# One kernel, four layers: how the maxima are placed, and how the exponentials of wide key tiles are cut

**Trace summary.** How to read it: one execution, slowest core, us unless ns; L and a number is a source line. 1 busy time by engine, 2 the same in 40 slices (tenths; PEclk the granted TensorE clock), 3 DMA queues, 4 the chain that set the end, 5 groups by cost and what they waited for, 6 DMA issues and landing times.

```text
span 1579.5 us, 23766 instructions
## 1 busy us (share of the span) xinstructions
PE 1446.4 (92%) x7759; PEld 1062.9 (67%) x7759; DVE 699.3 (44%) x2450; ACT 451.0 (29%) x765; POOL 445.7 (28%) x533
## 2 busy tenths in 40 slices
PE   7999999899999999897887989898888798899998
PEld 4666655567777776555555656566666588899998
DVE  5643346333333333346676677677658211400000
ACT  1211111012111111114555455454435421122111
POOL 1100000153222221513344343343212333334342
PEclk9998999999999999998998899998898799999999
DMA  9300100011122121224344443434431477799996
GB/s 336 99 27 27 40 0 1 14 57 61 61 62 64 63 61 49 71 77 141 89 122 149 118 137 102 122 112 144 125 97 57 160 248 250 254 333 347 335 347 226
DMA packets 89094, 204.81 MB, mean 130 GB/s; under 512 B 11629, under 2 KB 45551, under 8 KB 78992
## 3 DMA queue, kind: packets, MB, share of 16 engines
q1 hardware_dynamic: 72512, 167.99, 31.9%
q0 software_dynamic: 12096, 32.13, 7.0%
q10 hardware_dynamic: 4368, 3.17, 0.7%
HBM read 151.48 MB, written 52.17 MB: 129 GB/s over the span
## 4 chain that ended last, share of the span: by engine, by line
PE 79%; DMA 8%; DVE 5%; ACT 4%; issue 3%; ACTq 1%; POOL 0%; DVEq 0%; POOLq 0%
PE psum L731 11%; PE psum L613 9%; PE psum L901 8%; PE psum L911 8%; DMA qT<-max_T 7%; PE psum L710 6%; PE psum L624 5%; PE psum L804 5%; PE psum L779 5%; PE psum L757 3%; ACT arena L1133 3%; PE psum L857 2%; PE psum L828 2%; PE psum L530 2%; PE psum L837 2%
## 5 line engine op out<-in xcount | busy, mean ns | idle before, releaser
L1729 DVE CUSTOM_DVE_ANT_0 work<-psum,mask 128x384 bf16<-128x384 f32 (+1 forms) x512 | 232.2, 485 | 152.5 <-PE psum L757 150.4
L1133 ACT ACTIVATE arena<-psum 128x512 f32<-128x512 f32 (+1 forms) x256 | 179.3, 703 | 254.1 <-PE psum L779 250.5
L779 PE MATMUL psum<-qT,kz 100*128 100x384 f32 (+1 forms) x512 | 137.5, 354 | 65.4 <-DMA qT<-max_T 44.4
L731 PE MATMUL psum<-arena,work 128*128 x568 | 185.0, 468 | 3.0 <-ACT work L1048 2.5
L757 PE MATMUL psum<-kz,qT 96*128 96x384 f32 (+1 forms) x512 | 173.9, 412 | 11.0 <-DVE small L1729 10.3
L1805 POOL DMA_INDIRECT work<-normed,token_of x71 | 67.5, 951 | 350.5 <-PE psum L692 208.8
L613 PE MATMUL psum<-arena 128*128 128x512 f32 x320 | 153.3, 625 | 0.0
L901 PE MATMUL psum<-arena 128*128 128x128 f32 x1248 | 150.8, 281 | 1.0 <-issue 1.0
L779 PEld LDWEIGHTS psum<-qT,kz 100*128 100x128 f32 x512 | 90.8, 212 | 87.0 <-DMA qT<-max_T 47.5
L901 PEld LDWEIGHTS psum<-arena 128*128 128x128 f32 x1248 | 147.7, 198 | 1.3 <-issue 1.3
L911 PE MATMUL psum<-arena 128*128 128x256 f32 x624 | 141.4, 380 | 1.1 <-DMA arena<-in_w 1.1
(11 more groups left out here) (220 smaller groups left out, 2005.8 us busy)
## 6 DMA issues: line engine op xcount, KB each, us to landing
arena<-in_w SPq DMA_DIRECT2D x78, 1024.0 KB
strips<-hi SPq DMA_DIRECT2D x64, 256.0 KB
kz<-strips SPq DMA_DIRECT2D x64, 192.0 KB, 3.9
qT<-strips SPq DMA_DIRECT2D x32, 384.0 KB, 5.2
results<-work SPq DMA_DIRECT2D x71, 128.0 KB, 1.7
strips<-lo SPq DMA_DIRECT2D x32, 256.0 KB
normed<-work SPq DMA_DIRECT2D x14, 512.0 KB, 4.4
X<-in_x SPq DMA_DIRECT2D x8, 512.0 KB, 9.9
```

The source lines that it names most:

```text
L731: m = e.matmul(psum[:, pair[u], 0:INTER], xsT0[:, b % 2, c * P:(c + 1) * P], wu0[:, bass.ds(x, 1), c, u * INTER:(u + 1) * INTER], start=(c ...
L779: m = e.matmul(psum[:, bk, at:at + w], kz[slot][0:ROWS_T, hd, j * P:(j + 1) * P], qT[0:ROWS_T, slot, half, lo_q:hi_q], start=True, stop=True)
L1133: e.activation(pT(u, j)[:, 2 * half:2 * half + 2, 0:w], src, ACT.Exp, scale=1.0 / E ** 0.5).then_inc(p_exped, 1)
L1729: e.tensor_tensor_reduce(masked[:, n % 2, 0:w], psum[:, bank_of["scores", u, i, hd], at:at + w], mask[:, P - off:P - off + w], 1.0, MASKED ...
```

**Timings so far.**

| what | value |
|---|---|
| time, median of 3 | 1576.06 us |
| the profiled execution: its own time, its span | 1581.2 us, 1579.5 us |
| TensorE busy over the span | 1446.4 us, 92% |
| VectorE, ScalarE, GpSimd busy | 699.3, 451.0, 445.7 us |
| DMA `qT<-max_T` on the chain that ended last | 7% |
| first and last start of the copy to `max_T` (L1139), 32 of them, 0.57 us each | 711.6, 1231.6 us |
| 920 to 1020 us: TensorE, VectorE, ScalarE busy | 85.65, 68.58, 49.18 us |
| 920 to 1020 us: granted TensorE clock | 0.90 |

**Computes.**

```python
def _L1_attn_ref(x, Wq, bq, Wk, bk, Wv, bv, Wp, bp):
    H, WINDOW = 16, 128
    d = E // H                                  # 16
    q, k, v = proj(Wq, bq), proj(Wk, bk), proj(Wv, bv)
    energy = jnp.einsum('bhqd,bhkd->bhqk', q, k)
    out_of_window = jnp.abs(idx[:, None] - idx[None, :]) > WINDOW
    energy = jnp.where(out_of_window, fmin, energy)
    att = jax.nn.softmax(energy / jnp.sqrt(E), axis=-1)
    out = jnp.einsum('bhqk,bhkd->bhqd', att, v)
    return out.transpose(0, 2, 1, 3).reshape(B, N, E) @ Wp.T + bp
```

**Change tried.** Each transposed part of the maxima is laid out so that the rows of the two halves of the heads start at partitions 0 and 32; `max_parts` grows to 32 columns for each half, zeroed once by VectorE, and the turned tile has 36 rows and not 8. ScalarE copies the rows of each half from PSUM straight to rows 96 to 99 of `qT`, in step 4, and `max_T` and its two DMAs are gone. The exponentials of wide tiles are one instruction for each head, which waits for the product of that head alone, and the bank of a head counts as free when its own exponential is done. `exps_before` counts the exponentials that come before one. `AGAIN_AT` and `VALUES_AT` name the steps 7 and 11 that stood as numbers.

```diff
@@ -59,6 +59,8 @@
 
 NU = B * NG
 PRE = 4 * NG
+
+AGAIN_AT, VALUES_AT = 7, 11
...
@@ -196,8 +198,8 @@
         qT = over("qT", 2048, [P, SLOTS, G // 2, N], F32R)
         hi = over("hi", 6144, [P, 2, N], F32R)
         lo = over("lo", 7168, [P, 2, N], F32R)
-        max_T = over("max_T", 8192, [P, N], F32R)
-        max_parts = over("max_parts", 8704, [P, TPB, G, 2], F32R)
+
+        max_parts = over("max_parts", 8192, [P, TPB, G // 2, 32], F32R)
         work = sb("work", [P, 8192])
         ident = sb("ident", [P, P])
         before = sb("before", [P, P])
...
+                return p_exped, exps_before(*k) + 1
             if kind == "maxima":
-                return max_T_made, k[0] + 1
+                return maxima_placed, G // 2 * (k[0] + 1)
             if kind == "values":
                 return oT_made, k[0] + 1
             if kind == "o":
...
@@ -476,6 +476,12 @@
         AGAIN = (3, 4)
 
         Y_BANKS, LATER_Y, LATER_RING = (0, 1), (2, 5), ((0, 1), (3, 4))
+
+        def exps_before(u, j, hd):
+
+            wide = [window(n)[1] - window(n)[0] > 2 * P for n in range(TPB)]
+            per = [G if w else G // 2 for w in wide]
+            return u * sum(per) + sum(per[:j]) + (hd if j < TPB and wide[j] else hd // 2)
 
         def m_ring(s):
 
...
@@ -765,7 +771,7 @@
             lo_q, hi_q = window(j)
             w = hi_q - lo_q
             if j == 0 and half == 0:
-                e.wait_ge(max_placed, 16 * 2 * (u + 1))
+                e.wait_ge(maxima_placed, G // 2 * (u + 1))
             for k in range(2):
                 hd = 2 * half + k
                 if w > 2 * P:
...
@@ -787,8 +793,8 @@
             fill(e, ("maxima", u), bk)
             e.wait_ge(maxima_made, 2 * (u + 1))
             for t in range(TPB):
-                m = e.transpose(psum[0:2 * G, bk, t * P:(t + 1) * P],
-                                max_parts[:, t, :, :].rearrange("p h s -> p (h s)").bitcast(F32), ident[:, :])
+                m = e.transpose(psum[0:32 + G, bk, t * P:(t + 1) * P],
+                                max_parts[:, t, :, :].rearrange("p a r -> p (a r)")[:, 0:32 + G].bitcast(F32), ident[:, :])
             m.then_inc(bank_full[bk], 1)
 
         def pe_values(e, u, ring):
...
@@ -918,7 +924,7 @@
                 for half in range(2):
                     for u, i in unit(s, 0, 4):
                         pe_scores(e, u, i, half)
-                    for u, j in unit(s, 7, 4):
+                    for u, j in unit(s, AGAIN_AT, 4):
                         pe_again(e, u, j, half)
 
                     for b, t in qk_due(s):
@@ -932,9 +938,9 @@
                         for u, _ in unit(s, 4, 1):
                             pe_maxima(e, u, ring)
                     else:
-                        for u, _ in unit(s, 11, 1):
+                        for u, _ in unit(s, VALUES_AT, 1):
                             pe_values(e, u, ring)
-                        for u, _ in unit(s, 14, 1):
+                        for u, _ in unit(s, VALUES_AT + 3, 1):
                             pe_out_rows(e, u, ring)
                         for b, t in v_due(s):
                             pe_v(e, b, t, ring)
...
@@ -1070,25 +1076,23 @@
                     act_turned_rows(e, 1, k, xsT1)
                 for k in blocks_at(s, UP_AT, 1):
                     act_hidden1(e, k)
-                for u, j in unit(s, 7, 4):
+                for u, j in unit(s, AGAIN_AT, 4):
                     act_exp(e, u, j, 0)
                 for norm, first in ((2, TURN_AT[0]), (3, TURN_AT[1])):
                     for b, _ in batch(s, first):
                         xnT_free(e, norm, b)
                         act_turned(e, norm, b, xnT[:, NORM[norm, b] % 2, 0, :])
-                for u, _ in unit(s, 5, 1):
-                    act_place_maxima(e, u)
-                for u, _ in unit(s, 12, 1):
+                for u, _ in unit(s, VALUES_AT + 1, 1):
                     if u > 0:
                         e.wait_ge(*done["o", u - 1])
                     e.wait_ge(*done["values", u])
                     e.activation(oT, psum[:, bank_of["values", u], :], ACT.Copy).then_inc(oT_made, 1)
-                for u, j in unit(s, 7, 4):
+                for u, j in unit(s, AGAIN_AT, 4):
                     act_exp(e, u, j, 1)
                 for b, t in qk_due(s):
                     act_high(e, b, *divmod(t, 2))
                 for u, _ in unit(s, 4, 1):
-                    act_maxima(e, u)
+                    act_place_maxima(e, u)
                 for b, _ in batch(s, 28):
                     act_projected(e, b, 0)
                     act_projected(e, b, 1)
...
@@ -1123,26 +1127,24 @@
             n = u * TPB + j
             if half == 0 and n >= 5:
                 e.wait_ge(*done["values", (n - 5) // TPB])
-            bk = bank_of["again", u, j, 2 * half]
             for i in range(2):
-                e.wait_ge(*done["again", u, j, 2 * half + i])
-            if w > 2 * P:
-                src = psum[:, bk:bk + 2, 0:w]
-            else:
-                src = psum[:, bk, :].rearrange("p (h n) -> p h n", h=2)
-            e.activation(pT(u, j)[:, 2 * half:2 * half + 2, 0:w], src, ACT.Exp, scale=1.0 / E ** 0.5).then_inc(p_exped, 1)
-
-        def act_maxima(e, u):
-            if u > 0:
-                e.wait_ge(max_placed, 16 * 2 * u)
+                hd = 2 * half + i
+                bk = bank_of["again", u, j, hd]
+                e.wait_ge(*done["again", u, j, hd])
+                if w > 2 * P:
+                    e.activation(pT(u, j)[:, hd, 0:w], psum[:, bk, 0:w], ACT.Exp, scale=1.0 / E ** 0.5).then_inc(p_exped, 1)
+                elif i == 1:
+                    e.activation(pT(u, j)[:, hd - 1:hd + 1, 0:w], psum[:, bk, :].rearrange("p (h n) -> p h n", h=2), ACT.Exp,
+                                 scale=1.0 / E ** 0.5).then_inc(p_exped, 1)
+
+        def act_place_maxima(e, u):
+
+            if u >= SLOTS:
+                e.wait_ge(*done["again", u - SLOTS, TPB - 1, G - 1])
             e.wait_ge(*done["maxima", u])
-            e.activation(max_T[0:2 * G, :], psum[0:2 * G, bank_of["maxima", u], :], ACT.Copy).then_inc(max_T_made, 1)
-
-        def act_place_maxima(e, u):
-            e.wait_ge(max_T_made, u + 1)
             for half in range(G // 2):
-                e.dma_start(qT[ROWS_S:ROWS_T, u % SLOTS, half, :].bitcast(F32),
-                            max_T[4 * half:4 * half + 4, :].bitcast(F32)).then_inc(max_placed, 16)
+                e.activation(qT[ROWS_S:ROWS_T, u % SLOTS, half, :], psum[32 * half:32 * half + G, bank_of["maxima", u], :],
+                             ACT.Copy).then_inc(maxima_placed, 1)
 
         def act_projected(e, b, c):
             if c == 0 and b > 0:
...
@@ -1476,6 +1478,7 @@
 
         def dve_no_tokens(e):
             e.memset(jump[:, NX - 1:NX], float(PAD))
+            e.memset(max_parts[:, :, :, :].bitcast(F32), 0.0)
             e.memset(chosen[:, :, 0:1], 0.0)
             e.memset(restart1, 1.0).then_inc(so_far_made, 1)
             e.wait_ge(so_far_made, 1)
...
@@ -1733,14 +1736,14 @@
         def dve_maxima(e, u):
 
             b, g = divmod(u, NG)
-            m_in = mx[:, b % 2, :, G * g:G * g + G]
+            m_in = mx[:, b % 2, :, G * g:G * g + G].rearrange("p t (a h) -> p t a h", a=G // 2)
+            high, low = (max_parts[:, :, :, 0:G].rearrange("p t a (h s) -> p t a h s", s=2)[:, :, :, :, s] for s in range(2))
             if u > 0:
                 e.wait_ge(*done["maxima", u - 1])
             e.wait_ge(mx_made, (u + 1) * TPB * G)
-            e.tensor_scalar(max_parts[:, :, :, 0], m_in, -1.0, None, ALU.mult).then_inc(maxima_made, 1)
+            e.tensor_scalar(high, m_in, -1.0, None, ALU.mult).then_inc(maxima_made, 1)
             e.wait_ge(maxima_made, 2 * u + 1)
-            e.scalar_tensor_tensor(max_parts[:, :, :, 1], m_in, -1.0, max_parts[:, :, :, 0].bitcast(F32),
-                                   ALU.mult, ALU.subtract).then_inc(maxima_made, 1)
+            e.scalar_tensor_tensor(low, m_in, -1.0, high.bitcast(F32), ALU.mult, ALU.subtract).then_inc(maxima_made, 1)
 
         def dve_out_rows(e, u):
             b, g = divmod(u, NG)
...
@@ -1864,9 +1867,9 @@
                     e.tensor_tensor(X[:, t0:t0 + TPB, :], X[:, t0:t0 + TPB, :],
                                     b_p[:, :].rearrange("p (o c) -> p o c", o=1).broadcast_to([P, TPB, E]),
                                     ALU.add).then_inc(bias_added, 1)
-                for u, j in unit(s, 7, 4):
+                for u, j in unit(s, AGAIN_AT, 4):
                     w = window(j)[1] - window(j)[0]
-                    e.wait_ge(p_exped, (u * TPB + j + 1) * 2)
+                    e.wait_ge(p_exped, exps_before(u, j, G - 1) + 1)
                     if j > 0:
                         m = e.affine_select(out=pT(u, j)[:, :, 0:P], in_=pT(u, j)[:, :, 0:P], compare_op=ALU.is_ge, fill=0.0,
                                             base=0, pattern=[[0, G], [1, P]], channel_multiplier=-1)
```

(12 more changed lines are left out.)

**After the run.** Faster: a run takes 4.0% less time than it did.

The kernel after takes 1513.57 us (median of 4 runs, 1510.1 to 1517.01) against 1575.82 us for the kernel before (median of 4, one run more than in the table ahead, 1573.38 to 1584.33): a ratio of 0.9596, 95% interval 0.9553 to 0.9638. The profiled execution took 1514.26 us, with a span of 1512.5 us.

A forecast was written before the change was run, and what follows sets the result against it. TensorE and its waits were taken to set the time in the attention stretch. From 1576 us, 54 us for the DMA waits and 8 us for exponential waits came off: 1514 us, range 1490 to 1544.

The forecast's parts named there:

- The main cause: Attention: TensorE's product with the maxima waits for the DMA placing them, 44.4 us in 15 waits; should vanish.
- The forecast for this part: Attention, maxima copied by ScalarE instead of DMA: 54 us gained, 60% of at most 90 us.
- Each wait costs a second time through the clock: Attention, behind each DMA wait: granted clock falls to 0.50, then 0.73; 3.1 us of work lost, 46 us for 15.
- The 60% that was to remain: Attention: of 90 us freed at most, 54 us stay; waits for VectorE's mask operations and ScalarE fill part of the gap.
- the 80% foreseen: Attention: shorter groups bring VectorE, 70% busy before, to about 80% with its mask operations.
- The split exponentials: ScalarE in attention: two of 384 columns at about 0.49 us each against one of 0.81 us, 22 us over 128 pairs.
- The gain was set at 8 us: Attention: first bank free some 0.3 us sooner; 8 us back of the 20.6 us that products wait for exponentials.
- the forecast's way to a slower kernel: Attention: longer ScalarE queue holds banks 3 and 4 back, steps wait there, clock still falls; 1588 us; slower given 0.02.

**Why the prediction was right, and what in it was not.**

The forecast was 1514 us in 1490 to 1544; measured were 1513.57 us. The sum came out through terms that were partly off.

**The main cause, as forecast.** The forecast had TensorE's product with the row maxima wait, in every second group of four heads, for a small DMA that places the maxima as rows of `qT`. That is the main cause of the gain: these were 15 waits, 44.4 us, and none is left now that ScalarE copies the maxima there itself. With the copies by ScalarE alone, and the exponentials as before, the kernel took 1522.67 us against 1579.39, a ratio of 0.965, of the 0.9596 of the whole change. The forecast for this part was 54 us, and it is 47 to 64. With the two DMAs issued again in the kernel after, but awaited by TensorE nowhere, the kernel took 1510.97 us, so it was the dependence and not, within 0.7%, the issue or the traffic.

**Each wait costs a second time through the clock: right in kind, too large as a term of the gain.** The forecast took the stretch at half clock behind one wait, 3.1 us of work lost, times 15: 46 us. Between the first and the last copy of the maxima, which is what "the attention" means here, the granted clock went from 0.89 of 520.0 us to 0.97 of 454.6 us. By the same formula that is 57 us of work lost before and 14 after, 43 us less; but TensorE's busy time fell by only 29.7 us. Laying the trace's record of the clock over its products tells why: of 112.8 us at half clock in that stretch TensorE was busy in 91.0, since the half clock often began inside the wait, where nobody pays for it. That makes 45.5 us of work lost before and 13.2 after, 32 us less. The one wait that the forecast was worked out from, 3.8 us long at 862 us, is no typical one: there the clock fell only as the wait ended. In the 8 us behind each of the 15 waits the half clock adds up to 70 us, 35 us of work and not 46. The Trainium skill, "TensorE: Matmul & The Clock Gate", section "HAM oscillation — how this bites in real kernels", tells of the same pattern, a wait for a DMA that makes the next stretch start at the lower clock; the trace of before agrees, with 0.92 in the window of that wait and 0.50 in the next.

The wait is a cause of the low clock, not the only one. In the kernel before with eight useless products put ahead of the product with the maxima in every second group, where nearly all the waits are, 1.56 us where they were read, the time at half clock between 700 and 1260 us fell from 134 to 90 us, and the useful products of the attention took 21 us less. But the filler itself took 25.4 us and left 27.6 of the 44.4 us of wait, so the kernel gained only 0.4%. And with the second scores one step later, where no wait for this DMA is left, 101 of the 134 us at half clock remain.

**The 60% that was to remain.** Of 90 us 54 were counted, with VectorE and ScalarE to eat the rest. The share held: with the copies alone 44.4 us of wait and some 38 us by the clock formula are freed (0.89 of 520.0 us, then 0.96 of 467.7), and the stretch is 52 us shorter, 0.63 of 83. The reason for the rest was only half right, so the share was in part luck. Some 14 us are the clock's: TensorE's busy time fell by 24.1 us and not by 38. The other 16 us are new waits: for the copies of transposed rows 5.6 to 10.8 us, a new 4.1 us for the DMA that places queries, for exponentials 11.9 to 14.0, for the mask operations 7.9 to 9.8, and smaller ones. The mask operations and exponentials, which the forecast named, are 4 us of it; that the DMA of the queries would come into play was missed. In the whole change VectorE rose to 77% over the attention, near the 80% foreseen.

**The split exponentials: the cost was mis-sized.** Two of 384 columns were put at 0.49 us each, and they take 494 ns. The forecast then charged ScalarE 2 x 0.49 - 0.81 us for each of 128 pairs, 22 us. Measured are 188.1 us busy against 179.3, only 9 us, because the two instructions of a pair overlap: by (126.5 - 112.3) us over 128 pairs, 0.11 us. The Trainium skill, "ScalarE: Activation LUTs", section "What ACT_TABLE_LOAD costs", states 186 ns + 0.833 ns for each element, with immediate scale and bias, and an overlap of about 93 ns back to back. That gives an estimate of 506 ns for 384 columns where the trace has 494, and 93 ns is near the trace's 0.11 us, so the trace agrees with both. The gain was set at 8 us; alone the split took 1568.88 us against 1579.39, a ratio of 0.9938 or 6 to 14 us, with the waits for exponentials down from 20.6 to 5.2 us. They did not rise, as the forecast's way to a slower kernel had it.

**Not asked in the forecast: why that DMA was late at all.** It ran beside large transfers issued by SyncE: those that place keys and queries, and stores issued with them (DMA share 0.98 in 862 to 866 us). In the kernel before, with these held back until the maxima of two units earlier had landed, it took some 5.4 us and not 7 to 8, and the kernel took 1550.98 us against 1577.53. Which of the held transfers made it late stays open. And slack alone was no cure: with the product and all behind it one step later the wait was gone, and the kernel took 1587.09 us against 1579.39. Other waits of TensorE had taken its place, 81.6 us in all where there had been 83.2; that they come from the new order of work is argued, not shown.

**What to carry to other kernels.**

When TensorE waits for a small DMA, price the wait and the slow clock behind it together, count the slow clock only where TensorE has work in it, and expect other waits to take some of it back: here about six tenths of the sum came. Taking the dependence away paid; filling the wait with useless products gave back some clock and cost about as much. Look at what is issued at the same time: a small transfer on the path that runs beside large ones can be late, and holding those back cost two lines here and gave 1.9%. Before moving a consumer a step later, look at what it will meet there; before splitting an instruction, allow for the overlap of neighbours.

**What the runs showed of the hardware.**

The 15 waits of TensorE for the small DMA in the kernel before were 0.98 to 4.34 us long. At 14 of them a stretch at 1.2 GHz began, from 0.3 us ahead of the wait to 1.1 us behind it; the one without was 1.70 us long. Two of the 14 were only 1 us long, so the length of the wait alone does not tell whether the clock falls; what else it answers to was not tried. Eight products, 1.56 us, put at the head of one of those short waits kept 2.4 GHz there; of 13 waits filled so, eight were still met by a fall. ScalarE writes four partitions of 512 columns from PSUM to other partitions of SBUF in 0.587 us, no longer than the 0.585 us that it mostly spent to issue the DMA that did the same and that then took 7 to 8 us in every second group of heads.
